# A two-layer pair kernel whose last stage is turned from token-major to channel-major

## The edit

In the first stage the out gate of the own groups is made channel-major by three products of 512 columns, with one sigmoid of 128x512, and stored so; a and its gate remain token-major, in products of 256 columns, two tiles to a bank. Their sigmoids and gatings take two tiles at once (before: four sigmoids of 128x256 and four gatings of 128x128 in a group). The array that holds a and then x is laid out row by row.

In the finish x is scaled first (GpSimd), then transposed, copied, and multiplied with Wo as the stationary operand in one product of 384 columns; before, the copied x was stationary in three products of 128 columns, and the scaling came behind them. The bias, the gate and the residual are applied channel-major, so y needs no transpose ahead of Wg and Wle. The transposes of y go into the output bank instead, ahead of the product with Wout. The product that put the output bias into that bank is gone; VectorE adds the bias where it added y. ScalarE's copy of y stays, since it makes the row's sum, but nothing reads the copy. The factors of x come from a chain of 14 small VectorE operations (before 17), and x is now scaled with them ahead of its transpose. Most parts of a row are done one step earlier.

```diff
@@ project @@
             def gate_own(h):
-                for u in range(GT * h, GT * (h + 1)):
-                    dve.wait_ge(own_sigmoid, u + 1)
-                    dve.tensor_tensor(at[:, u % LB, u // LB], own_bank(u)[:, 0:D], own_gates[h % OWN_SLOTS][:, u % GT, 0:D],
-                                      ALU.mult).then_inc(own_gated, 1)
+                tiles_of_rows = at[:].rearrange("p i n d -> p (i n) d")
+                for half in range(2):
+                    u = GT * h + 2 * half
+                    dve.wait_ge(own_sigmoid, 2 * h + half + 1)
+                    dve.tensor_tensor(tiles_of_rows[:, u:u + 2], own_bank(half)[:, :, 0:D],
+                                      own_gates[h % OWN_SLOTS][:, 2 * half:2 * half + 2], ALU.mult)\
+                        .then_inc(own_gated, 1)
 
             def prepare_own_b():
...
             def gates_of_own(h):
                 slot = h % OWN_SLOTS
-
-                wait(act, own_gated, GT * (h + 1 - OWN_SLOTS))
+                act.wait_ge(out_gate_multiplied, h + 1)
+
                 wait(act, gate0_stored[slot], 16 * (h // OWN_SLOTS))
-                for u in range(GT * h, GT * (h + 1)):
-                    act.wait_ge(own_multiplied, u + 1)
-                    act.activation(own_gates[slot][:, u % GT], own_bank(u)[:, D:3 * D], ACT.Sigmoid)\
+                act.activation(out_gates[slot][:], out_gate_bank[:], ACT.Sigmoid).then_inc(out_gate_done, 1)
+
+                wait(act, own_gated, 2 * (h + 1 - OWN_SLOTS))
+                for half in range(2):
+                    act.wait_ge(own_multiplied, 2 * h + half + 1)
+                    act.activation(own_gates[slot][:, 2 * half:2 * half + 2], own_bank(half)[:, :, D:2 * D], ACT.Sigmoid)\
                         .then_inc(own_sigmoid, 1)
 
...
             def multiply_own(g):
                 pe.wait_ge(low_done, g + 1)
+                wait(pe, sigmoid_done, g)
+                product(g, OF_B.index("Wgb"), gate_bank(g)).then_inc(gate_multiplied, 1)
                 wait_linear_read(g)
-                product(g, OF_B.index("Wgb"), gate_bank(g)).then_inc(gate_multiplied, 1)
-                wait(pe, own_gated, GT * (g - 1) + 1)
                 product(g, OF_B.index("Wb"), lin_bank(g)).then_inc(linear_multiplied, 1)
+
+                wait(pe, out_gate_done, g)
+                out_high, out_low = (const[part][:, 2 * D:3 * D] for part in ("own_high", "own_low"))
+                pe.matmul(out_gate_bank[:], out_low, zt_high[g % zt_ring][:], start=True, stop=False)
+                pe.matmul(out_gate_bank[:], out_high, zt_low[g % zt_ring][:], start=False, stop=False)
+                pe.matmul(out_gate_bank[:], out_high, zt_high[g % zt_ring][:], start=False, stop=True)\
+                    .then_inc(out_gate_multiplied, 1)
+                own_high, own_low = (const[part][:, 0:2 * D] for part in ("own_high", "own_low"))
                 for t in range(GT):
-                    if t < GT - 1:
-                        wait(pe, own_gated, GT * (g - 1) + t + 2)
-                    else:
-                        pe.wait_ge(sigmoid_done, g + 1)
-                    sums = own_bank(GT * g + t)[:, 0:n_own]
+                    half = t // 2
+                    if t % 2 == 0:
+                        wait(pe, own_gated, 2 * (g - 1) + half + 1)
+                    sums = own_bank(half)[:, t % 2]
                     high, low = (part[g % zt_ring][:, t * P:(t + 1) * P] for part in (zt_high, zt_low))
-                    pe.matmul(sums, low, const["own_high"][:], start=True, stop=False)
-                    pe.matmul(sums, high, const["own_low"][:], start=False, stop=False)
-                    pe.matmul(sums, high, const["own_high"][:], start=False, stop=True).then_inc(own_multiplied, 1)
+                    pe.matmul(sums, low, own_high, start=t % 2 == 0, stop=False)
+                    pe.matmul(sums, high, own_low, start=False, stop=False)
+                    last = pe.matmul(sums, high, own_high, start=False, stop=t % 2 == 1)
+                    if t % 2 == 1:
+                        last.then_inc(own_multiplied, 1)
...
@@ finish @@
+        def scale_row(engine, n):
+            wait(engine, x_row_turned, n + 1 - scaled_x_ring)
+            return engine.tensor_tensor(
+                scaled_x[n % scaled_x_ring][:], x_rows[:, n],
+                const["rstd"][:, n * LB:(n + 1) * LB].unsqueeze(2).to_broadcast([P, LB, D]), ALU.mult)
...
 
-            def transpose_y(n):
+            def turn_x(n):
+                pe.wait_ge(x_scaled, n + 1)
+
+                wait(pe, x_row_copied, n)
+                for t in range(LB):
+                    last = pe.transpose(ps_t[:, t * P:(t + 1) * P], scaled_x[n % scaled_x_ring][:, t], ident[:])
+                last.then_inc(x_row_turned, 1)
+
+            def project_x(n):
+                pe.wait_ge(x_row_copied, n + 1)
+
+                wait(pe, y_part_ready, n - 1)
+                pe.matmul(ps_q[n % 2][:, 0:L], const["Wo"][:], xt[n % 2][:], start=True, stop=True).then_inc(q_ready, 1)
+
+            def multiply_out(n):
                 pe.wait_ge(y_ready, n + 1)
 
-                wait(pe, y_copied, n)
+                wait(pe, summed, n - 1)
                 for t in range(LB):
-                    last = pe.transpose(ps_y[:, t * P:(t + 1) * P], y[n % y_ring][:, t * D:(t + 1) * D], ident[:])
-                last.then_inc(y_transposed, 1)
-
-            def turn_x(n):
-
-                wait(pe, proj_ready, n - 1)
-                for t in range(LB):
-                    last = pe.transpose(ps_q[n % 2][:, t * P:(t + 1) * P], x_rows[:, t, n], ident[:])
-                last.then_inc(x_row_turned, 1)
-
-            def project_x(n):
-
-                pe.wait_ge(x_row_copied, n + 1)
-                for t in range(LB):
-                    last = pe.matmul(ps_q[n % 2][:, t * D:(t + 1) * D], xt[n % 2][:, t * P:(t + 1) * P],
-                                     const["Wo"][:], start=True, stop=True)
-                last.then_inc(q_ready, 1)
-
-            def multiply_y(n):
-                pe.wait_ge(y_copied, n + 1)
-
-                wait(pe, gate1_ready, n)
-                wait(pe, right_ready, n // 2)
-                if n % 2 == 1:
-                    pe.matmul(ps_g[:, L:L + 2], const["Wr"][:], row_sum[(n // 2) % 2][:], start=True, stop=True)
-                pe.matmul(ps_g[:, 0:L], const["Wg"][:], yt[n % 2][:], start=True, stop=True)\
-                    .then_inc(gate1_in_ready, 1)
-
-                wait(pe, mixed_ready, n)
-                pe.matmul(ps_l[:, 0:L], const["Wle"][:], yt[n % 2][:], start=True, stop=True)\
-                    .then_inc(left_ready, 1)
-
-            def multiply_out(n):
+                    tile = slice(t * P, (t + 1) * P)
+                    pe.matmul(ps_o[n % 2][:, tile], y[n % y_ring][:, tile], ident[:], is_transpose=True,
+                              start=t == 0, stop=False)
                 pe.wait_ge(mixed_ready, n + 1)
                 pe.wait_ge(w_out_ready, n + 1)
-
-                wait(pe, summed, n - 1)
-
-                pe.matmul(ps_o[n % 2][:, 0:L], select[:], bout_parts[:], start=True, stop=False)
                 for t in range(LB):
                     last = pe.matmul(ps_o[n % 2][:, t * D:(t + 1) * D], mixed[n % 2][:, t * P:(t + 1) * P],
                                      w_out[n % 2][:], start=False, stop=t == LB - 1)
                 last.then_inc(out_ready, 1)
 
+            def multiply_y(n):
+                pe.wait_ge(y_ready, n + 1)
+
+                wait(pe, gate1_ready, n)
+                if n % 2 == 1:
+                    pe.wait_ge(y_summed, n + 1)
+                    wait(pe, right_ready, n // 2)
+                    pe.matmul(ps_g[:, L:L + 2], const["Wr"][:], row_sum[(n // 2) % 2][:], start=True, stop=True)\
+                        .then_inc(right_in_ready, 1)
+                pe.matmul(ps_g[:, 0:L], const["Wg"][:], y[n % y_ring][:], start=True, stop=True)\
+                    .then_inc(gate1_in_ready, 1)
+
+                wait(pe, mixed_ready, n)
+                pe.matmul(ps_l[:, 0:L], const["Wle"][:], y[n % y_ring][:], start=True, stop=True)\
+                    .then_inc(left_ready, 1)
+
             def step(r):
-                for part, row in ((transpose_y, r - 1), (project_x, r + 1), (turn_x, r + 2), (multiply_out, r - 3), (multiply_y, r - 1)):
+                for part, row in ((project_x, r + 1), (turn_x, r + 2), (multiply_out, r - 2), (multiply_y, r)):
                     if exists(row):
                         part(row)
 
...
-            def copy_y(n):
-                act.wait_ge(y_transposed, n + 1)
-
-                wait(act, left_ready, n - 1)
-                act.activation(yt[n % 2][:], ps_y[:, 0:L], ACT.Identity,
-                               accum_out=row_sum[(n // 2) % 2][:, n % 2:n % 2 + 1])\
-                    .then_inc(y_copied, 1)
+            def sum_row(n):
+                act.wait_ge(y_ready, n + 1)
+
```

(107 more changed lines are left out.)

139 lines of the change are left out of this document (55 added, 84 removed).

## The computation

```python
# layer 0; x is 1 x 384 x 384 x 128, float32
z_n = _layernorm(z, norm_g, norm_b)
a = _linear(z_n, Wa, ba) * sigmoid(_linear(z_n, Wga, bga))
b = _linear(z_n, Wb, bb) * sigmoid(_linear(z_n, Wgb, bgb))
x = jnp.einsum('bijd,bjkd->bikd', a, b)
x = _layernorm(x, normo_g, normo_b)
y = z + _linear(x, Wo, bo) * sigmoid(_linear(z_n, Wgo, bgo))
# layer 1, pair = y
left = pair @ W_left + b_left + pair @ W_eq + b_eq
right_sum = jnp.sum(pair @ W_right + b_right, axis=2, keepdims=True)
gate = sigmoid(pair @ W_gate + b_gate)
out = (left * right_sum * gate) @ W_out + b_out
return _layer_norm(out + pair, ln_scale, ln_bias)
```

## The kernel as it stood

| | us |
|---|---|
| time, median of 3 | 1066.06 |
| lowest, highest | 1065.82, 1148.26 |
| time of the profiled execution | 1065.69 |
| its span on the slowest core | 1063.8 |
| PE, ACT, DVE, POOL busy | 973.6, 787.5, 756.8, 726.6 |

### Profiler output for the unedited kernel

The page is one execution under the profiler, slowest core; times in us unless marked ns, Lnnn a source line. Parts: engine busy times, 40 slices in busy tenths (PEclk is TensorE's granted clock), DMA queues, the critical chain, the costliest instruction groups (busy, mean ns, idle before and its releaser), DMA issues. The chain is left out here.

```text
span 1063.8 us, 19561 instructions; the slowest of 8 cores (1058.0 to 1063.8 us)
## 1 busy us (share of the span) xinstructions
PE 973.6 (92%) x5506; PEld 770.5 (72%) x5506; DVE 756.8 (71%) x2082; ACT 787.5 (74%) x1699; POOL 726.6 (68%) x773
## 2 busy tenths in 40 slices
PE   7999999999999999999999965997777769999992
PEld 6899998888888888888888852554444448888882
DVE  7877778999999999999999840332222246788887
ACT  3688889999999999999999961332222225788886
POOL 4877756888889888889888850333232345688885
PEclk9999999999999999999999986999999969999997
DMA  8676878999999999999999899999999963155413
GB/s 261 189 208 187 212 211 212 280 290 280 291 287 304 277 276 290 292 290 286 277 303 282 253 275 263 337 329 343 327 344 323 343 210 128 61 178 178 164 76 119
DMA packets 75178, 266.89 MB, mean 251 GB/s; under 512 B 6977, under 2 KB 25922, under 8 KB 65986
## 3 DMA queue, kind: packets, MB, share of 16 engines
q1 hardware_dynamic: 74882, 264.91, 81.0%
q10 hardware_dynamic: 192, 0.74, 0.4%
HBM read 171.25 MB, written 94.37 MB: 250 GB/s over the span
## 5 line engine op out<-in xcount | busy, mean ns | idle before, releaser
L676 POOL TENSOR_TENSOR gated_b<-linear,gate 128x512 f32<-128x512 f32 x192 | 248.1, 1292 | 91.6 <-ACT linear L619 74.8
L472 DVE TENSOR_TENSOR zt_low<-ps_zt,zt_high 128x512 fp32r<-128x512 f32 x288 | 198.1, 688 | 52.7 <-ACT zt_high L607 52.7
L439 DVE BATCH_NORM_STATS2 stats<-incoming 128x6 f32<-128x256 f32 x576 | 225.2, 426 | 5.4 <-DMA incoming<-z_all 5.4
L659 POOL TENSOR_TENSOR zn<-incoming,rstd 128x384 f32<-128x384 f32 x252 | 205.0, 828 | 0.0
L613 ACT ACTIVATE gate<-ps_gate,bgb_col 128x512 f32<-128x512 f32 x267 | 186.0, 697 | 6.3 <-PE ps_gate L734 2.4
L607 ACT ACTIVATE zt_high<-ps_zt 128x512 fp32r<-128x512 f32 x288 | 175.0, 608 | 2.1 <-PE ps_zt L726 0.4
L902 POOL TENSOR_TENSOR square_sum<-square_sum,x_square 128x384 f32<-128x384 f32 x64 | 64.8, 1012 | 159.8 <-ACT x_square L885 159.7
L726 PE MATMUL ps_zt<-identity,zn 128*128 128x128 f32 x1152 | 172.2, 272 | 0.5 <-POOL zn L670 0.5
L726 PEld LDWEIGHTS ps_zt<-identity,zn 128*128 128x128 f32 x1152 | 144.1, 141 | 36.9 <-POOL zn L670 0.7
L880 ACT ACTIVATE x_out<-ps_x 128x384 f32<-128x384 f32 x64 | 31.5, 493 | 168.8 <-PE ps_x L928 168.8
L862 DVE COPY a_then_x<-ps_turned 128x288 f32<-128x288 f32 x64 | 29.3, 458 | 163.4 <-ACT x_square L885 163.4
(11 more groups left out here) (171 smaller groups left out, 2071.2 us busy)
## 6 DMA issues: line engine op xcount, KB each, us to landing
incoming<-z_all SPq DMA_DIRECT2D x144, 512.0 KB, 10.4
b_scratch<-gated_b SPq DMA_DIRECT2D x71, 1024.0 KB, 7.5
b_more<-b_scratch SPq DMA_DIRECT2D x64, 576.0 KB, 20.7
incoming<-b_scratch SPq DMA_DIRECT2D x50, 576.0 KB, 20.7
gate_scratch<-own_gates SPq DMA_DIRECT2D x36, 256.0 KB, 3.8
fgate<-gate_scratch SPq DMA_DIRECT2D x12, 768.0 KB, 7.1
fz<-z_rows SPq DMA_DIRECT2D x12, 768.0 KB, 8.7
out<-result SPq DMA_DIRECT2D x11, 768.0 KB, 3.6
```

Of the source, the lines that this page charges most:

```text
L439: dve.bn_stats(stats[s % STATS_RING][:, ((g % STATS_G) * GT + t) // 2, :], z_tiles(g)[:, t:t + 2].rearrange("p t c -> p c t")).then_inc(me ...
L472: dve.tensor_tensor(zt_low[g % zt_ring][:], ps_zt[g % turned_ring][:], zt_high[g % zt_ring][:].bitcast(F32), ALU.subtract).then_inc(low_do ...
L659: pool.tensor_tensor(zn[g % zn_ring][:, NORM_ACT:GT], z_tiles(g)[:, NORM_ACT:GT], scale, ALU.mult)\
L676: pool.tensor_tensor(to, linear[of_pool(g) % linear_slots][:], gate[g % gate_slots][:], ALU.mult)\
```

## A guess before measuring

TensorE was taken to bound the kernel: 0.2 us less a row over 46 steady rows gives 9 us, so 1066 minus 9 is 1057 us, between 1046 and 1070; start and first stage add nothing to the sum.

## Measured

New time over old: 0.9893, so faster.

The ratio of the new kernel's time to the old one's is 0.9893, 95% interval 0.9877 to 0.9909: 1.1% faster. On 1065.8 us this is 1054.4 us, 11.4 us less; the executions themselves took 1053.44 and 1053.99 us. In a second comparison the ratio was 0.9885 (0.9859 to 0.9911).

A forecast was written before the change was run, and what follows sets the result against it.

The forecast's parts named there:

- The bound: Finish: TensorE, busy for all of a 20 us stretch, sets the row, 3.69 us from one ps_l to the next.
- First wrong term: Finish, TensorE: removing the output bias product frees 0.26 us a row, from about 3.6 to about 3.34 us.
- Second wrong term: Finish row set at 3.4 us, not 3.34, for ScalarE's 3.15 us a row in fixed order and single banks.
- The projection as one product with Wo stationary: Finish, TensorE: one 384-column product with two weight loads has as many columns as the three replaced; no gain counted.
- Third wrong term: Start of the finish: x waits for its factors, 1.5 us lost, partly hidden; y's products a step earlier return about 1.
- the earlier step: Start of the finish: starting y's products a step earlier gives about 1 us back.
- The first stage: TensorE is the limit; four tiles take 2.1 us in old and new products alike, so nothing moves.
- The feared case: First stage: 256-column products stay at 0.18 us, held by weight loads; 24 us over 36 own groups, time 1081 us.

## Afterwards

### Why the prediction was right in the whole, and wrong in three of its terms

The forecast was 1057 us, 9 us faster; measured were 1054.4 us, 11.4 us faster. Where a row is spoken of, it is one of the 47 stretches of the finish between the products of y by Wl+We, which are called ps_l here; the start runs from the triangle's last product to the first ps_l, the drain from the last ps_l to the end.

**What gave the gain.** The main cause is the product that put the output bias into the output bank, gone from TensorE. In the finish TensorE was busy in 20.00 of 20 us, so a product taken away shortens each row. With that product alone left out of the old kernel, a row fell from 3.549 to 3.373 us and the finish from 205.6 to 197.1 us. With it alone put back into the new kernel, a row rose from 3.344 to 3.514 and the finish from 194.8 to 203.2 us. So 8.4 to 8.5 of the 10.8 us that the finish became shorter are this product, seen from both sides (8.3 and 8.0 of them in the rows). With the projection put back as three products a row grew by 0.020 us, and the two together are the whole gain of a row in the steady part, 3.575 to 3.374 us.

**The bound.** The prediction said that TensorE's own order of work sets the row. That was right. After the change it is still busy in all of the steady stretch, and all three changes of its work (bias product out, bias product in, three projections) moved the row by what they changed on TensorE.

**First wrong term: the product at 0.26 us a row.** It was read from its start to the start of the next product, 992.06 to 992.32 us in the old trace. That is from one recorded start to the next, not what its removal frees. The three transposes ahead of it took 0.24 us to its start; with the product removed they take 0.33 us to the start of the output products, and the row shrinks by 0.176 us. Over 47 rows that is 8.3 us, not 12. The right price stood elsewhere in the trace before: in the first stage twelve products of the same size, one behind the other, take 2.11 us, 0.176 each. The prediction had read 0.18 us there and used it for the first stage alone.

**Second wrong term: an allowance that was not needed.** The prediction took TensorE's row from about 3.6 us to 3.34, and then set it at 3.4, for ScalarE in a fixed order and single banks. There was no such loss: ScalarE is busy 18.46 of 20 us and TensorE doesn't wait for it in the steady rows. The two errors cancelled: 0.2 us a row was forecast, 0.205 measured over the 47 rows. That agreement was luck. The projection as one product with Wo stationary was forecast at nothing; put back as three products it cost 0.020 us a row, 0.9 us in all. The weight loads fell from 16.92 to 15.04 us in 20, and hardly any of that was time: six loads fit behind six passes.

**Third wrong term: the start.** Forecast was a loss of 1.5 us, because x is scaled and turned only after its factors, less 1 us for the earlier step: 0.5 us lost, which was then left out of the sum. Neither size was read from the trace. Measured, the start became shorter, 17.8 to 15.9 us, and the drain 0.7 us longer: 1.2 us gained. The loss was there. TensorE waited 7.67 us for the first scaled row, where before it had turned and projected two rows by then. Core 2 after:

```profile
865.56 0.90 PE L1124 MATMUL ps_t<-identity,scaled_x 128*128 128x128 f32 x3 [7.67 <-DVE scaled_x L1076]
...
870.10 1.00 POOL L1386 TENSOR_TENSOR y<-y_part,fz 128x384 f32<-128x384 f32 x1 [2.83 <-DVE y_part L1268]
...
871.90 0.81 PE L1161 MATMUL ps_l<-y,Wle_c 128*128 128x384 f32 x2
```

Core 5 before:

```profile
861.43 1.51 PE L1118 MATMUL ps_q<-identity,a_then_x 128*128 128x128 f32 x6 [2.44 <-PEq L803]
...
868.88 0.90 PE L1118 MATMUL ps_q<-identity,a_then_x 128*128 128x128 f32 x3 [3.07 <-DVE proj L1261]
...
870.57 0.99 POOL L1395 TENSOR_TENSOR y<-y_part,fz 128x384 f32<-128x384 f32 x1 [0.67 <-DMA fz<-z_rows]
...
871.62 0.90 PE L1111 MATMUL ps_y<-identity,y 128*128 128x128 f32 x3 [1.84 <-POOL y L1395]
...
875.52 1.49 PE L1140 MATMUL ps_l<-yt,Wle_c 128*128 128x384 f32 x2
```

The first y starts 13.8 us behind the triangle's last product after the change and 12.8 us behind it before, in the mean of eight cores (13.8 and 13.2 on the two shown; the one shown before is one of two that waited for the load of z). So the late x cost 1.0 us. From the first y to the first ps_l it is 2.1 us after and was 5.0 before: 2.9 us gained where the prediction counted on 1 from the earlier step. With everything behind y moved one step later in the new kernel y came at the same 13.8 us, and the start took 1.1 us more, 0.6 of it left in the whole finish. The remaining 1.8 us behind y (0.8 after the loss of 1.0) are what the prediction left out. In the old kernel y's transposes, its copy, a projection and more transposes stood between y and ps_l, and TensorE's clock was at its lower level, 1.2 GHz (granted 0.50), for all of them. The stretches show it (PE, PEld, DVE, ACT, POOL, granted clock, DMA), the first two before, the last two after:

```profile
874.00:876.00 2.00, 2.00 (x6) 1.25 (x5) 0.71 (x3) 0.73 (x2) 1.13 (x2) 0.50 0.99 393
876.00:878.00 2.00, 2.00 (x10) 1.43 (x9) 0.62 (x1) 0.66 (x2) 0.85 (x1) 0.59 1.01 421
```

```profile
870.00:872.00 2.00, 1.84 (x7) 0.97 (x6) 0.62 (x1) 0.87 (x3) 1.91 (x3) 0.84 0.96 316
872.00:874.00 2.00, 2.00 (x11) 1.26 (x10) 1.22 (x2) 1.58 (x5) 1.62 (x2) 1.00 1.04 298
```

Counted from the triangle's last product, the clock is back at 2.4 GHz for good after 17.5 to 20.3 us before (19.1 in the mean of eight cores) and 14.5 to 17.0 us after (15.6). So before, the first ps_l itself still ran at the lower level on most cores; after, the clock was back by then or within 0.7 us. What the clock may be worth is seen among the cores of the new kernel, in its two traces: where the clock was back within 14.8 us the start took 15.6 us, and where it took 16.5 us or more the start took 16.3. How the 1.8 us divide between the clock and the work that no longer stands ahead of ps_l was not separated. The drain's 0.7 us lie behind TensorE: from its last group of output products to the end it is 18.2 us before and 19.1 after (three cores of each), mostly a chain of VectorE operations; what made it longer was not tested.

**The first stage.** Forecast: nothing moves. That held to within 0.4 us at the triangle's end, though the stage itself ended 1.1 us earlier. A group of the core's own tokens takes 3.98 us (3.94 before), and with the new first stage and the old finish the mean span was 1064.2 us against 1063.9 for the old kernel. The feared case, 256-column products no faster than 384-column ones, is ruled out: 0.12 us against 0.18.

The Trainium skill, "TensorE: Matmul & The Clock Gate", section "Back-to-back issue gap", gives for a lone product columns divided by 2.4, plus 2.5 ns, an estimate of 109, 162 and 216 ns for 256, 384 and 512 columns, and for a stream of weight-load and product pairs, which these are, about 131 ns at 512 columns. The trace is within a tenth of the first, with 0.120, 0.176 and 0.23 us, and does not agree with the second; the measurement decides.

**A word on the busy share.** The Trainium skill, "Perfetto Trace Analysis", section "Identifying the Most-Contended Engine", says that TensorE's matmul busy share is no good measure of how near it is to its peak, and that its share of peak operations and the share of weight loads should be used instead. Here the first half holds: 20.00 of 20 us before and after, while the row fell by 6%. The weight loads' share alone would have misled, though: the three-product projection raised it from 15.04 to 16.82 us of 20 and the row by only 0.6%. Start-to-start times of TensorE's groups were the measure that worked.

### What to carry to other kernels

On an engine that never idles, the time from an operation's start to the next start need not be what its removal gives (here 0.26 us against 0.176). Look for the same form in a uniform run of its own kind elsewhere in the trace (here 0.176 us a product in the first stage), and at how long its neighbours take with another successor (here 0.33 us for y's transposes ahead of another product stood in the same row as 0.24 for x's). Fewer weight loads are worth little where each hides behind a pass. And at the seam of two stages count the chain from the first input to the first product of each new stage, at the clock that the rows show there: here four groups on TensorE at the lower clock (871.62 to 875.52) took 3.9 us, more than a whole row.

### What the runs showed of the hardware that was not expected

Three transposes of 128 columns take 0.24 to 0.25 us up to the next start when the one-pass bias product of 384 columns follows, and 0.32 to 0.33 when transposes or the output products of two passes follow: in four kernels, with the bias product present (991.82 to 992.06 and 955.03 to 955.28) and absent (951.42 to 951.75 and 980.36 to 980.68). The row lengths (0.176 and 0.170 us for a product of 0.26) agree with it. The first stage shows the same: right behind transposes a one-pass product of 512 columns takes 0.32 us (102.39 to 102.71), the next one 0.23 (102.71 to 102.94). So a product there seems to be recorded some 0.08 us early, and its transposes as much too short. What in TensorE makes the difference stays open.

At the seam of the two stages TensorE's clock was back for good 3.5 us earlier after the change in the mean of eight cores (15.6 us behind the triangle's last product against 19.1), although its pause was longer (7.67 us in one piece, against 2.44, 3.07 and 1.84 us with work between). On three of the eight cores before, the clock even rose 7 to 9 us behind that product and fell again some 3 us later. That the order of the pauses is the cause was not tested.
